# Normalising finished rows inside the attention, a slot table from one-hot products, expert rows gathered by token, and first-layer expert weights fetched per tile

### What is the reference?

```python
x = x + _L0_xattn_ref(ctx_1024, _layernorm(x), ...)      # 16 heads of 64; keys: 1024 tokens + 64 context rows
x = x + _L0_ffn_ref(_layernorm(x), ...)
x = x + _L1_xattn_ref(_layernorm(x), ctx_1024, mask, ...)
x = x + _L1_ffn_ref(_layernorm(x), ...)

def _L0_ffn_ref(x, gate_w, w1, b1, w2, b2, gamma, beta):
    residual = x                                          # already normalised once
    xn = (x - mu) * rsqrt(var + 1e-5) * gamma + beta      # normalised a second time
    probs = softmax(xn @ gate_w)                          # 8 experts
    w, idx = top_k(probs, 2)
    w = w / sum(w)
    h = gelu(xn @ w1[e] + b1[e])                          # 256 -> 1024, per expert
    out_e = h @ w2[e] + b2[e]                             # 1024 -> 256
    return sum_e cw[e] * out_e + residual
```

### What was edited?

Four things are done. (1) As soon as a `wo` unit has finished two row tiles, the attention itself takes their statistics (DVE), both powers (POOL), writes the twice normalised rows to `rows`, adds the once normalised ones to `x_sb`, transposes them (`lt`), and computes their logits (`gt`); `lt` and `gt` run as late units of steps 3, 5 and 6 of three pairs of the second sequence for the first sequence's four quarters, and in the drain after step 128 for the other four. SP stores the rows to DRAM in token order. The stage between attention and routing goes. (2) Routing picks on the logits themselves, and instead of scattering rows it builds a table `token` (the token of each slot) from 32 matmuls of one-hot matrices. (3) Each expert tile's rows are gathered from DRAM by that table with one indirect DMA per tile; the clearing of the slots goes with the slots. (4) Only the second-layer weights are loaded for all experts, now during routing; a tile's first-layer matrix, 1 MB, is fetched from DRAM into one of two buffers, and the DVE copy `put_first` goes.

The diff, cut to its core:

```diff
@@ perceiver_attention
+    FINISH = [(kind, PAIRS - 1, i) for i in range(4) for kind in ("lt", "gt")]
         if k >= PAIRS_ALL:
-            lists = {1: ((), (("wo", k - 1, 1),)), 2: ((), (("wo", k - 1, 2),)), 4: ((), (("wo", k - 1, 3),))}
+            lists = {1: ((), (("wo", p, 1),)), 2: ((("lt", p, 0),), (("wo", p, 2),)), 3: ((("gt", p, 0),), (("lt", p, 1),)),
+                     4: ((("gt", p, 1),), (("wo", p, 3),)), 5: ((("lt", p, 2),), ()), 6: ((("gt", p, 2),), ()),
+                     7: ((("lt", p, 3),), ()), 8: ((("gt", p, 3),), ())}
+        n = 3 * (k - PAIRS)
+        for at, u in zip((3, 5, 6), FINISH[n:n + 3] if k >= PAIRS else ()):
+            second[at] = u
-    LAST = STEPS + 6
+    LAST = STEPS + 9
@@ sync
+            def store_rows(q):
+                sp.wait_ge(ln_rows, 2 * q + 2)
+                sp.dma_start(rows_dram[2 * q * P:2 * (q + 1) * P, :].rearrange("(t p) d -> p t d", p=P), rows[:, 2 * q:2 * q + 2, :]
+                             ).then_inc(rows_stored, 16)
@@ gpsimd
+            def powers(q):
+                pool.wait_ge(ln_ve, 2 * q + 2)
+                nc.gpsimd.tensor_tensor(power[:, q], ve[:, q], neghalf[:, :, :], ALU.pow).then_inc(ln_pow, 1)
@@ tensor
+                elif kind == "lt":
+                    q = quarter(k, i)
+                    pe.wait_ge(ln_rows, 2 * q + 2)
+                    for c in range(DC):
+                        for t in range(2):
+                            mm = nc.tensor.transpose(ps[:, bank, (2 * c + t) * P:(2 * c + t + 1) * P],
+                                                     rows[:, 2 * q + t, c * P:(c + 1) * P], ident[:])
+                elif kind == "gt":
+                    pe.wait_ge(c_act, act_after[("lt", k, i)])
+                    for t in range(2):
+                        for c in range(DC):
+                            mm = nc.tensor.matmul(ps[:, bank, t * E:(t + 1) * E], xn_t[:, c, t * P:(t + 1) * P], gw[:, c, :],
+                                                  start=(c == 0), stop=(c == DC - 1))
@@ vector
+                    if k % PAIRS == PAIRS - 1:
+                        dve.wait_ge(c_dve, dve_after[u])
+                        statistics(quarter(k, i))
+            def statistics(q):
+                for t in (2 * q, 2 * q + 1):
+                    nc.vector.bn_stats(six[:, t, :], x_sb[:, t, :]).then_inc(ln_stats, 1)
+                ...
+                nc.vector.tensor_scalar(ve[:, q, 0, :], var, EPS, None, ALU.add).then_inc(ln_ve, 1)
+                nc.vector.scalar_tensor_tensor(ve[:, q, 1, :], ve[:, q, 0, :], EPS, var, ALU.mult, ALU.add).then_inc(ln_ve, 1)
+            def finish(q):
+                dve.wait_ge(ln_pow, q + 1)
+                for t in range(2):
+                    nc.vector.tensor_scalar(rows[:, 2 * q + t, :], x_sb[:, 2 * q + t, :], mv[:, 2 * q + t, 0:1],
+                                            power[:, q, 1, t:t + 1], ALU.subtract, ALU.mult).then_inc(ln_rows, 1)
+                ...
+                for t in range(2):
+                    row = x_sb[:, 2 * q + t, :]
+                    nc.vector.tensor_scalar(row, row, grow[:, t:t + 1], drop[:, t:t + 1], ALU.mult, ALU.subtract).then_inc(ln_x, 1)
+                for q in range(8):
+                    if FINISHED[q] + 2 == g:
+                        finish(q)
@@ route, choose_slots
-            for k in range(2):
-                for t in range(TILES):
-                    pool.indirect_dma_start(slots[:, :], bass.IndirectOffsetOnAxis(ap=slot[k][:, t:t + 1], axis=0),
-                                            h[:, t, :], None).then_inc(scattered, 16)
+            pe.wait_ge(tiles_ready, 1)
+            for n in range(PICKS):
+                if n % CHUNK == 0:
+                    pe.wait_ge(rows_ready, n // CHUNK + 1)
+                mm = nc.tensor.matmul(ps[:, 3, 0:SLOT_TILES], is_row[:, n, :], is_tile[:, n, :], start=(n == 0), stop=(n == PICKS - 1))
+            def rows_of(c):
+                some = slice(c * CHUNK, (c + 1) * CHUNK)
+                V.tensor_tensor(is_row[:, some, :], row_of[:, some].unsqueeze(2).to_broadcast([P, CHUNK, P]),
+                                row_number[:, :].unsqueeze(1).to_broadcast([P, CHUNK, P]), ALU.is_equal).then_inc(rows_ready, 1)
+            rows_of(0)
+            step(V.tensor_tensor(is_tile[:, :, :], tile_of..., tile_number..., ALU.is_equal))
+            V.tensor_tensor(is_tile[:, :, :], is_tile[:, :, :], token_number..., ALU.mult).then_inc(tiles_ready, 1)
+            for c in range(1, PICKS // CHUNK):
+                rows_of(c)
+            ...
+            step(V.tensor_copy(token[:], ps[:, 3, 0:SLOT_TILES]))
@@ expert_tiles
-            def load_rows(s, j):
-                sp.wait_ge(x_turned, s - 1 + LEAD)
-                sp.dma_start(rows[:, j, :], slots[ds(s * P, P), :]).then_inc(rows_loaded[j], 16)
+            def load_first(s, j):
+                e = sp.value_load(tile_expert[0:1, ds(s, 1)], min_val=0, max_val=E - 1)
+                sp.wait_ge(h_done, s * 2 - 2 + LEAD)
+                sp.dma_start(w1s[:, j, :].rearrange("p (c h) -> p c h", c=DC),
+                             a["L0_ffn_w1"][ds(e, 1), :, :].rearrange("e (c p) h -> p (e c) h", p=P)).then_inc(w1_loaded[j], 16)
+        def _(pool):
+            pool.wait_ge(rows_stored, 16 * 8)
+            for s in range(NT):
+                if s >= 2:
+                    pool.wait_ge(x_turned, s - 1 + LEAD)
+                pool.indirect_dma_start(rows[:, s % 2, :], None, rows_dram[:, :],
+                                        bass.IndirectOffsetOnAxis(ap=token[:, s:s + 1], axis=0)).then_inc(rows_loaded[s % 2], 16)
-            def put_first(s):
-                e = dve.value_load(tile_expert[0:1, ds(s, 1)], min_val=0, max_val=E - 1)
-                dve.wait_ge(h_done, s * 2 + LEAD)
-                nc.vector.tensor_copy(w1s[:, :], w1[:, ds(e * (DC * FF), DC * FF)]).then_inc(w1_put, 1)
@@ build
-                def clear_slots(sp):
-                    sp.dma_start(slots.rearrange("(t p) d -> p t d", p=P), zero..., ).then_inc(zeroed, 16)
-                    layer_norm_transposed(nc, "ln1", x_sb, h, ps, ident, ..., xn_t,
-                                          nested=True, add_residual=True, keep_rows=True, prefetch=load_experts)
```

More of the change, by code:

```diff
@@ L89, in _ @@
             statistics(x, 0)
[L90 to L101, removed]
+            with dve.Fori(0, TILES // 4) as g:
+                for j in range(4):
+                    t = g * 4 + j
+                    nc.vector.tensor_scalar(h[:, t, :], x[:, t, :], mean[:, ds(t, 1)], rstd[:, ds(t, 1)],
+                                            ALU.subtract, ALU.mult).then_inc(stats_done, 1)
+            dve.wait_ge(stats_done, 2 * TILES)
+            statistics(h, 1)
             with dve.Fori(0, TILES // 4) as g:
@@ L105, in _ @@
                 for j in range(4):
-                    nc.vector.tensor_scalar(stage[:, j, :], src[:, g * 4 + j, :], mean[:, ds(g * 4 + j, 1)],
+                    nc.vector.tensor_scalar(stage[:, j, :], h[:, g * 4 + j, :], mean[:, ds(g * 4 + j, 1)],
                                             rstd[:, ds(g * 4 + j, 1)], ALU.subtract, ALU.mult).then_inc(staged, 1)
[L108 to L115, removed]
         @block.gpsimd
@@ L120, in _ @@
             pool.wait_ge(const_ready, 1)
-            for r in range(rounds):
+            for r in range(2):
                 pool.wait_ge(agg, 7 * (r + 1))
@@ L234, in _, with perceiver_attention @@
             act.wait_ge(evac, 2 * DC + 1)
-def perceiver_attention(nc, a, x_sb, ln_t, ctx_ln_t, ident, ps):
+def perceiver_attention(nc, a, x_sb, ln_t, ctx_ln_t, ident, ps, gamma, beta, rows, logits, rows_dram, rows_stored):
     NQ = TPB
@@ L281, in perceiver_attention, with quarter @@
         act_after[u], dve_after[u] = na, nd
+    def quarter(k, i):
+        return (k // PAIRS) * 4 + i
+    FINISHED = {quarter(u[1], u[2]): g for g in range(LAST) for units in shared_units(g) for u in units
+                if u[0] == "wo" and u[1] % PAIRS == PAIRS - 1}
     with ExitStack() as ctx:
@@ L300, in perceiver_attention @@
         ot = sb("ot", [P, 2, TOK])
+        gw = sb("gw", [P, DC, E])
+        xn_t = sb("xn_t", [P, DC, 2 * P])
+        six, mv = sb("six", [P, TILES, 6]), sb("mv", [P, TILES, 2])
+        ve, power = sb("ve", [P, 8, 2, 2]), sb("power", [P, 8, 2, 2])
+        grow, drop = sb("grow", [P, 2]), sb("drop", [P, 2])
+        neghalf = sb("neghalf", [P, 2, 2])
+        gw_loaded, ln_stats, ln_ve, ln_pow, ln_small, ln_rows, ln_x = (
+            sem(n) for n in ("gw_loaded", "ln_stats", "ln_ve", "ln_pow", "ln_small", "ln_rows", "ln_x"))
         zeroed, ctx2_done = sem("zeroed"), sem("ctx2_done")
@@ L341, in _ @@
                 load_wo(k)
+                if k == PAIRS + 3:
+                    for q in range(4):
+                        store_rows(q)
+            for q in range(4, 8):
+                store_rows(q)
         @block.gpsimd
@@ L357, in normalise @@
```

(194 more changed lines are left out.)

74 lines of the change are left out of this document (31 added, 43 removed).

### Where does the old version spend its time?

The page is one execution under the profiler, slowest core; times in us unless marked ns, Lnnn a source line. Parts: engine busy times, 40 slices in busy tenths (PEclk is TensorE's granted clock), DMA queues, the critical chain, the costliest instruction groups (busy, mean ns, idle before and its releaser), DMA issues. The chain is left out here.

```text
span 1810.3 us, 28535 instructions
## 1 busy us (share of the span) xinstructions
PE 1583.7 (87%) x9848; PEld 1110.3 (61%) x9848; DVE 975.5 (54%) x1776; ACT 803.2 (44%) x1679; POOL 475.2 (26%) x517
## 2 busy tenths in 40 slices
PE   0699999999999999999999995404999998579999
PEld 0466666666666666666666663404999997345566
DVE  4265565565555556556555565421333333677785
ACT  0355455454544545545454551102545543234454
POOL 1132332333333233233323331042000000643310
PEclk9999999999999999999999998556999999699999
DMA  4100000000000000000000003611112111300000
GB/s 163 32 1 13 1 12 13 1 13 12 5 9 12 13 1 13 12 1 13 13 2 12 4 1 138 234 61 62 52 53 57 55 52 52 114 24 12 24 12 24
DMA packets 60195, 63.36 MB, mean 35 GB/s; under 512 B 6860, under 2 KB 55480, under 8 KB 60088
## 3 DMA queue, kind: packets, MB, share of 16 engines
q1 hardware_dynamic: 57016, 53.55, 9.3%
q0 software_dynamic: 3072, 8.39, 1.4%
HBM read 45.41 MB, written 16.52 MB: 34 GB/s over the span
## 5 line engine op out<-in xcount | busy, mean ns | idle before, releaser
L590 DVE TENSOR_SCALAR_CACHE_REDUCE at_probs<-ps,at_ctx_nmx 128x1024 f32<-128x1024 f32 x256 | 318.6, 1282 | 301.6 <-PE ps L380 301.6
L532 ACT ACTIVATE at_pt<-ps 128x512 f32<-128x512 f32 x256 | 138.9, 595 | 487.1 <-PE ps L394 487.1
L357 POOL TENSOR_SCALAR at_probs<-at_probs,at_rden 128x1088 f32<-128x1088 f32 x256 | 296.7, 1172 | 164.2 <-DVE at_rden L598 164.2
L525 ACT ACTIVATE at_probs<-at_probs,at_nmx 128x1088 f32<-128x1088 f32 x256 | 306.4, 1202 | 7.2 <-DVE at_probs L590 6.8
L394 PEld LDWEIGHTS ps<-ident,at_probs 128*128 128x128 f32 x2048 | 227.1, 141 | 119.1 <-issue 66.1
L394 PE MATMUL ps<-ident,at_probs 128*128 128x128 f32 x2048 | 272.8, 276 | 2.4 <-ACT at_pt L532 2.4
L380 PE MATMUL ps<-at_k_nat,at_q_nat 64*128 64x512 f32 x1024 | 254.4, 615 | 5.8 <-issue 2.6
L415 PE MATMUL ps<-at_pt,at_v_tok 128*64 128x256 f32 x2048 | 249.1, 386 | 0.0
L415 PEld LDWEIGHTS ps<-at_pt,at_v_tok 128*64 128x64 f32 x2048 | 135.8, 136 | 95.0 <-issue 37.7
L604 DVE COPY at_pt<-ps 128x512 f32<-128x512 f32 x256 | 164.5, 684 | 48.4 <-PE ps L394 48.4
L352 POOL COPY at_probs<-at_s_ctx 128x128 f32<-128x128 f32 x128 | 37.0, 289 | 542.7 <-PE ps L400 396.0
(11 more groups left out here) (226 smaller groups left out, 1845.7 us busy)
## 6 DMA issues: line engine op xcount, KB each, us to landing
ex_w<-in_L_ffn_w SPq DMA_DIRECT2D x16, 1024.0 KB, 12.8
slot_rows<-zero SPq DMA_DIRECT2D x1, 4992.0 KB, 16.2
ex_rows<-slot_rows SPq DMA_DIRECT2D x39, 128.0 KB, 2.0
ex_b2r<-in_L_ffn_b SPq DMA_DIRECT2D x39, 128.0 KB, 2.9
slot_results<-ex_y SPq DMA_DIRECT2D x39, 128.0 KB, 2.7
at_w_pair<-in_L_xattn_Wkv SPq DMA_DIRECT2D x32, 128.0 KB, 2.4
x_sb<-in_x SPq DMA_DIRECT2D x1, 2048.0 KB, 8.9
at_w_pair<-in_L_xattn_Wq SPq DMA_DIRECT2D x16, 128.0 KB, 2.4
```

The source lines that it names most:

```text
L357: nc.gpsimd.tensor_scalar(cols, cols, rden[:, g % SLOTS, h:h + 1], 1.0, ALU.mult, ALU.mult).then_inc(normed, 1)
L525: nc.scalar.activation(cols, cols, ACT.Exp, bias=nmx[:, s, h:h + 1], scale=-1.0, accum_out=den[:, s, h:h + 1]).then_inc(exp_done, 1)
L532: nc.scalar.activation(pt[:, (m // 2) % 2, 0, 4 * i:4 * i + 4, (m % 2) * P:(m % 2) * P + P], ps[:, TB + i, :].rearrange("p (c q) -> p c q" ...
L590: nc.vector.tensor_scalar(probs[:, s, token_cols(h)], psf[:, 1024 * h:1024 * h + TOK], -1.0, ctx_nmx[:, t // 4, c:c + 1], ALU.mult, ALU.mi ...
```

### How long did it take before?

| what | before |
|---|---|
| time, median of 3 runs | 1806.63 us (1805.68 to 1810.76) |
| profiled execution, its span | 1812.1 us, 1810.3 us |
| busy over the span | PE 87%, DVE 54%, ACT 44%, POOL 26% |
| 45 to 1075 us (attention) | PE 1012.63 us busy, DVE 585.22 us, granted clock 1.00 |
| 1075 to 1150 us | PE 36.70 us busy, granted clock 0.77 |
| 1150 to 1225 us | PE 20.63 us busy, granted clock 0.50 |
| 1225 to 1600 us (experts, start of the next attention) | PE 320.21 us busy, granted clock 0.92 |
| two following first layers of the experts | begin at 1260.17 us and 1267.42 us |
| the 16 loads of expert weights, 1024 KB each | median 12.8 us from issue to landing; they are issued from 1113.28 us on, the last one or two after 1149 us |
| the last DVE work of the attention (the `wo` sum, 0.69 us) | at 1112.10 us |

### What happened to the run time?

Change in run time: -4.0%.

The kernel after takes 1738.82 us (median of 4 runs, 1734.66 to 1740.04), the one before in the same comparison 1808.7 us: a ratio of 0.9603, 95% interval 0.9567 to 0.9639. The profiled execution took 1734.66 us, its span is 1732.9 us. It is the fastest of its four, and the profiled one before (1812.1 us) lies above its median, so these two differ by 77.4 us and the medians by 69.9.

The account below looks back on a forecast made before the run. Bound: a serial stretch of 132.1 us between attention and experts. Some 35 us replace it, gaining 97 us; less 24 paid in the attention, 73 us, giving 1733 us, 1715 to 1755 in 8 of 10 cases.

Parts of the forecast that it names:

- The attention pays 24 us: In the attention: work moved into it lengthens it by 24 us together, late units and drain, taken off the 97 us gain.
- Eight late units: In the attention's steps: eight more units, each lengthening its step by roughly 1.3 us, cost about 12 us.
- The drain: At the attention's end: the last quarter's work follows the last sum, 8 us, and 4 us more for those interleaved before.
- The table's matmuls take 8 us: In routing: 32 one-hot matmuls take 8 us, estimated from 13.8 us for 64 similar gate matmuls; tables ahead 4 us.
- Starting the experts takes 7 us: Between routing and first expert matmuls: first gather, first weights and turning cost about 7 us.
- The tiles of the experts don't change: In the experts: tiles are 7.25 us apart, copies waited for TensorE, so removing them gives nothing.
- The way to a slower kernel: In the experts: each 1 MB fetch takes 12.8 us, eating 215 us, time 1948 us; held unlikely, slower given 0.04.
- Choosing the slots: In routing, between logits and experts: stays without its first softmax, about 16 us where it took 17.9.

### Why was the prediction right, and which of its terms were not?

The main cause: a serial stretch between the first attention and the experts, in which one engine after another worked alone, went from 132.1 to 43.8 us, and it began 14.3 us later, as the attention took on work for it. That moves the first expert matmul 74.0 us forward; the median fell by 69.9 us (1808.7 to 1738.82), and 73 were forecast. Measured in parts, each added to the one before it: with the first-layer weights fetched per tile alone the kernel took 1820.26 us, 11.7 more than the 1808.6 of the kernel before in that comparison; with the normalising and logits moved into the attention as well it took 1771.12, 49.1 less; and the one-hot table with gathers in place of the scatter gave the last 32.3 us. By the first expert matmul the normalising gives 43.4 us: 62.5 us of serial work less the 16 that the attention paid make 46, and in that kernel the scatter also waited about 5 us for the issue of loads. In the traces of these two kernels the last stage, whose code is the same, took 279.0 and 273.7 us, at mean granted clocks of 0.89 and 0.92, which is most of what the medians show beyond the 43.4; why the clock differed there is open.

- *The attention pays 24 us.* Too much: it paid about 16. The serial stretch began 14.3 us later, though the attention's own scores started 1.9 us earlier than in the trace before. That start is not put down to the change, as with the fetch alone, which leaves the attention as it was, they started 1.8 us earlier too. Eight late units cost 6.0 us, not 12: the price was taken from a whole step that a projection unit lengthens, but four of the units are transposes of 0.60 us, and the vector engine's share of the work (statistics, two rows' normalising) fitted into its waits for TensorE: the steps that hold it did not move. The drain, from the last scores to the last work, grew from 25.1 to 35.4 us, 10.4 us for 12 in the forecast.
- *The table's matmuls take 8 us.* Mis-sized: 13.9. The step took 64 records of the gate's matmuls in the trace before, 13.8 us, for 64 matmuls, and so put a little over half of that for the table's 32. The program of the kernel before issues 32 for the gate too; each fp32 matmul leaves two records, at the same 0.22 us each and the same granted clock of 0.50 (1.2 GHz) in both. The Trainium skill, in "FP8 and Floating Point Precision", section "TensorE Precision Notes", says that true FP32 takes four passes through the array; the trace shows two records per matmul, and not what happens within one.
- *Starting the experts takes 7 us.* It took 13.0. TensorE's program turns the bias ahead of the first rows, and the bias's small load was issued behind two 1 MB fetches and landed after 7.3 us; TensorE waited 11.23 us for it. With that load issued first it landed after 2.1 us, and the start took 8.3 us. The Trainium skill, in "DMA: Bandwidth & Descriptors", section "Queues, rings and completion order", says that each DMA engine consumes descriptors in ring order; the two landings agree. So the fetch per tile, held to be free, cost 4.7 us at its start by the place of this load, and when it was put into the kernel before alone, the stretch up to the first expert matmul grew by 7.1 us.
- *The tiles of the experts don't change.* Right: 7.25 us apart with and without the copies. The way to a slower kernel, a fetch of 12.8 us per tile, did not come: a fetch landed after 4.9 us. The 12.8 us were measured with sixteen such loads issued one behind another; eight in a row landed after a median of 11.8 us in the kernel after.

Choosing the slots, 16 us in the forecast, took 12.7: part of its last steps now runs beside the table's matmuls. The attention and the slots came out 13.0 us below the forecast, the table and the start 12.1 us above it, so that the sum came out closer than its terms is luck.

### What carries over to other kernels?

Here work of one engine after another between two stages cost its whole length, and the same work cost little inside a stage that another engine bounds: 62.5 us of normalising and logits became about 16, of which 10.4 lie in the drain, where the pipeline has no more scores to run beside it. Count the instructions in the code before taking a mean from a group's count in a trace. Issue a small load that the first instruction needs ahead of the large ones on its queue.

### What was not expected of the hardware?

- Issuing a row of large loads kept SP busy: in the kernel before, the first four 1 MB loads took 0.37 to 0.73 us each to issue, the fifth 4.25 us. With the scatter put back, SP took 19.2 us to issue eight, and that held up the end of the block by about 5 us.
- A normalising operation of VectorE took 0.41 us in the median, and up to 1.27 us beside GpSimd's scaling in SBUF:

```profile
590.78 1.57 DVE L646 TENSOR_SCALAR rows<-x_sb,at_mv,at_power 128x256 f32<-128x256 f32 x2
590.97 2.42 POOL L373 TENSOR_SCALAR at_probs<-at_probs,at_rden 128x1088 f32<-128x1088 f32 x2 [1.53 <-DVE at_rden L673]
```

  The Trainium skill, in "SBUF — State Buffer", section "Who interferes with whom", says that such operations can take a port pair that both engines share, and that the later one waits; these rows agree. The step was not longer for it.
- The last stage, the same code in all of these kernels, took 273.7 to 279.0 us from the experts' last matmul to the end, at mean granted clocks of 0.92 to 0.89. Of twelve executions of the kernel before, five with a mean granted clock of 0.951 took 1804.61 to 1807.02 us, seven with 0.949 took 1808.41 to 1811.77. Differences of some 5 us between two times are therefore read from the stretch itself.
